# Key stores, the tie decision and six placements in a merged attention loop

### Which function is being tuned?

```python
x = L0_attn_x                               # (8, 512, 256) float32
x = _layernorm(x + attention(x))            # 16 heads of 16, pre-norm, causal,
                                            # relative bias interpolated from 32x32 to 512x512
x = _layernorm(x + experts(x))
# experts: gate = x @ W_gate; the two highest of 8 (ties included) get softmax weights;
#   h = relu(x @ W1[e] + b1[e]); y = h @ W2[e] + b2[e]; (y * mask[..., None]).mean(over e)
```

### What does the change do?

Per half step SyncE issues the store of the split keys directly behind that of the split queries, ahead of its wait for job 10 and of both row loads. GpSimd's `lists` waits first for the count of ties (`po_free`), takes the tie decision, and only then waits for the indices and scatters. In the merged loop six placements change: X_AT, X1_AT and PARTS_AT one job earlier, the last three of STATS_AT three jobs later, MEANS_AT three jobs later. Before the loop TensorE's wait for the low part of the value weights moves from ahead of the first query scores to ahead of the first value projection. Amounts of work are the same.

```diff
--- before.py
+++ after.py
@@ -66,7 +66,7 @@
 V_AT = (9, 11)
 LAST_HEADS_AT = 1
 FIRST_X_AT = (1, 2)
-X_AT = (14, 16)
+X_AT = (13, 15)
 LAST_COLUMNS_AT = 3
 ROWS_AT = (4, 6)
 FIRST_X1_COLUMNS_AT = 19
@@ -78,15 +78,15 @@
 GATE_ROWS_AT = 6
 POSITIONS_AT = 10
 
-X1_AT = (17, 18)
+X1_AT = (16, 17)
 X1_MORE_AT = (0, 1)
 EXPONENTIALS_AT = 10
 
-STATS_AT = (0, 1, 2, 3)
+STATS_AT = (0, 4, 5, 6)
 LAST_HEADS_OUT_AT = 3
 FIRST_PARTS_AT = (3, 4)
-PARTS_AT = (16, 18)
-MEANS_AT = 5
+PARTS_AT = (15, 17)
+MEANS_AT = 8
 ROWS_OUT_AT = (6, 8)
 ROW_STATS_AT = (7, 9)
 ROW_MEANS_AT = 10
@@ -467,13 +467,12 @@
                 if half and one_more:
                     load_x(b + 3)
                 if more:
-                    store_split(b + 1, half, 0)
+                    for a in range(2):
+                        store_split(b + 1, half, a)
                     sp.wait_ge(st_ready, UJOBS * un + UJOBS // 2).then_inc(sp_wait_apart, 1)
-                    stored(b + 1, half, 0)
-                    load_rows(b + 1, half, 0, (0,))
-                    store_split(b + 1, half, 1)
-                    stored(b + 1, half, 1)
-                    load_rows(b + 1, half, 0, (1,))
+                    for a in range(2):
+                        stored(b + 1, half, a)
+                        load_rows(b + 1, half, 0, (a,))
                 if half == 0:
                     load_residual(b, post)
                 if more or half == 0:
@@ -630,11 +629,8 @@
                 pool.wait_ge(pay_ready, p + 1).then_inc(wait_apart, 1)
                 nc.gpsimd.tensor_scalar(tokf[:, :, :], tokf[:, :, :], float(N), None, ALU.add).then_inc(pool_step, 1)
 
-            def lists(p):
-                pool.wait_ge(idx_ready, p + 1).then_inc(wait_apart, 1)
-                for t in range(NT):
-                    for r in range(TOPK):
-                        scatter(t, r, scat)
+            def lists(p, k):
+                pool.wait_ge(po_free, k + 1).then_inc(wait_apart, 1)
                 nc.gpsimd.tensor_tensor(tied[0:1, 2:3], tied[0:1, 2:3], tied[0:1, 1:2], ALU.add).then_inc(pool_step, 1)
                 pool.wait_ge(pool_step, 4 * p + 2).then_inc(wait_apart, 1)
                 nc.gpsimd.tensor_scalar(tied[0:1, 1:2], tied[0:1, 0:1], float(TOPK * N), None, ALU.is_gt
@@ -645,12 +641,16 @@
                 pool.sem_inc(picks_taken, 1)
                 some = pool.value_load(tied_i[0:1, 0:1], min_val=0, max_val=1)
                 earlier = pool.value_load(tied_i[0:1, 1:2], min_val=0, max_val=B)
+                pool.wait_ge(idx_ready, p + 1).then_inc(wait_apart, 1)
                 with pool.If(some > 0):
 
                     for t in range(NT):
                         for r in range(TOPK, RANKS):
                             scatter(t, r, scat_ties)
                     pool.wait_ge(scat_ties, (earlier + 1) * (16 * NT * (RANKS - TOPK))).then_inc(wait_apart, 1)
+                for t in range(NT):
+                    for r in range(TOPK):
+                        scatter(t, r, scat)
 
             pool.sem_inc(newton_step, 1)
             pool.wait_ge(ln_step, LN_STEPS).then_inc(wait_apart, 1)
@@ -685,7 +685,7 @@
                         for a in range(2):
                             split(b + 1, half, a, qk_gen(b, half) + a)
                     if post:
-                        lists(b - 1)
+                        lists(b - 1, po_at(b, post, "pos"))
 
             for half in range(2):
                 step(0, half, False, True, True)
@@ -697,7 +697,7 @@
             for half in range(2):
                 step(B - 1, half, True, False, False)
             prepare_lists(B - 1)
-            lists(B - 1)
+            lists(B - 1, po_last("pos"))
             pool.wait_ge(scat, DMA_SCATTERS * B + 16).then_inc(wait_apart, 1)
 
         @block.scalar
@@ -1431,7 +1431,6 @@
             bias_products(2, wv_s).then_inc(bias_in, 1)
             for h in range(HH, H):
                 rel_product(h)
-            pe.wait_ge(w_low, 6)
             pe.wait_ge(ks_rel[0], 16)
             pe.wait_ge(r_low, H)
             for n in range(UJOBS):
@@ -1440,6 +1439,8 @@
                 query_scores(0, 0, n)
                 if n in V_AFTER:
                     j = V_AFTER.index(n)
+                    if j == 0:
+                        pe.wait_ge(w_low, 6)
                     project_v(j, 6 + j, gen_bank(6 + j))
             transpose_max(0, PROLOGUE_GEN - 1)
             pe.wait_ge(lists_w_in, 48)
```

### What does the profiler show before the change?

One profiled execution on the slowest core, in us unless ns is written; L12 is line 12 of the kernel. 1 busy time (PEld: TensorE's weight loads), 2 busy tenths in 40 slices (PEclk: granted clock), 3 DMA queues, 4 the chain that ended last, 5 costly groups with the idle time before them and its releaser, 6 DMA issues. The chain is left out here.

```text
span 1110.7 us, 23478 instructions
## 1 busy us (share of the span) xinstructions
PE 937.1 (84%) x7449; PEld 795.0 (72%) x7449; DVE 591.7 (53%) x1501; ACT 571.2 (51%) x1137; POOL 474.6 (43%) x688
## 2 busy tenths in 40 slices
PE   5779999898999999898504999999989999999920
PEld 4456776576767677575303999999989999999920
DVE  4765767576776767475323435453554543544424
ACT  3335565554655465456304556565655655655505
POOL 4524143426162543322335454455444455454424
PEclk9789999999999999899856999999999999999975
DMA  6926363644436262633405325242442322222346
GB/s 148 202 88 149 81 170 63 150 116 103 134 92 174 63 165 49 153 96 91 147 12 150 96 45 120 38 119 47 116 109 46 77 48 43 43 47 39 48 103 218
DMA packets 73241, 110.98 MB, mean 100 GB/s; under 512 B 10720, under 2 KB 56224, under 8 KB 69984
## 3 DMA queue, kind: packets, MB, share of 16 engines
q1 hardware_dynamic: 51728, 85.29, 29.4%
q0 software_dynamic: 17296, 20.79, 11.6%
q10 hardware_dynamic: 4160, 4.19, 1.1%
HBM read 67.29 MB, written 40.70 MB: 97 GB/s over the span
## 5 line engine op out<-in xcount | busy, mean ns | idle before, releaser
L925 DVE TENSOR_REDUCE mx<-sm 128x1 f32<-128x512 f32 (+2 forms) x384 | 178.5, 505 | 71.7 <-PE sm L1319 71.0
L764 ACT ACTIVATE probs<-st 128x512 f32<-128x512 f32 x320 | 184.5, 599 | 62.4 <-PE st L1332 53.8
L1797 ACT ACTIVATE hT<-ph,b_s 128x256 f32<-128x256 f32 x296 | 124.7, 475 | 131.1 <-PE ph L1732 130.9
L1746 PE MATMUL py<-w_hi,hT_hi 128*128 128x256 f32 x592 | 170.9, 289 | 15.1 <-issue 12.0
L1865 DVE TENSOR_TENSOR hT_lo<-hT,hT_hi 128x512 fp32r<-128x512 f32 x148 | 102.2, 691 | 148.0 <-ACT hT_hi L1800 148.0
L1732 PE MATMUL ph<-xT_hi,w_hi 128*128 128x256 f32 x592 | 169.4, 286 | 3.0 <-DVE xT_lo L1844 3.0
L1732 PE MATMUL ph<-xT_lo,w_hi 128*128 128x256 f32 x592 | 169.1, 286 | 0.0
L1732 PE MATMUL ph<-xT_hi,w_lo 128*128 128x256 f32 x592 | 169.0, 285 | 0.0
L1746 PE MATMUL py<-w_hi,hT_lo 128*128 128x256 f32 x592 | 168.0, 284 | 0.0
L1746 PE MATMUL py<-w_lo,hT_hi 128*128 128x256 f32 x592 | 167.8, 283 | 0.0
L1683 POOL DMA_INDIRECT acc<-ys,idx_a x80 | 130.6, 1632 | 58.4 <-issue 53.6
(11 more groups left out here) (235 smaller groups left out, 1704.9 us busy)
## 6 DMA issues: line engine op xcount, KB each, us to landing
scratch_qk<-early SPq DMA_DIRECT2D x32, 512.0 KB, 4.4
early<-in_w SPq DMA_DIRECT2D x16, 1024.0 KB, 5.5
qs<-scratch_qk SPq DMA_DIRECT2D x32, 256.0 KB, 3.7
ks<-scratch_qk SPq DMA_DIRECT2D x32, 256.0 KB, 5.3
early<-in_x SPq DMA_DIRECT2D x8, 512.0 KB, 5.3
qs<-scratch_qk SPq DMA_DIRECT2D x32, 128.0 KB, 4.4
ks<-scratch_qk SPq DMA_DIRECT2D x32, 128.0 KB, 4.6
xb<-in_x SPq DMA_DIRECT2D x8, 512.0 KB, 4.8
```

The lines of the kernel that those rows point to most:

```text
L764: nc.scalar.activation(probs[:, q, JOBS * (pair % 2) + j, :], st[n % ST_BANKS][:, :], ACT.Exp).then_inc(st_free, 1)
L925: ins = nc.vector.tensor_reduce(mx[:, 2 * pair + a, t:t + 1], bank[:, at:at + cols], AX.X, ALU.max)
L1746: ins = nc.tensor.matmul(py[h][:, 0:D], lhs[:, f, cols], rhs[e % 2][:, f, :], start=(f == 0 and n == 0), stop=(f == FC - 1 and n == 2))
L1797: nc.scalar.activation(hT[:, f, :], ph[i][:, f % 2, :], ACT.Relu, bias=b1_s[:, e, f:f + 1], scale=1.0).then_inc(h_ready, 1)
```

### How fast was the old version?

| | |
|---|---|
| median time | 1114.6 us |
| profiled execution: its own time | 1112.5 us |
| profiled execution: span | 1110.7 us |
| granted TensorE clock, mean | 0.941 |
| TensorE busy | 937.1 us (84%) |
| TensorE weight load busy | 795.0 us (72%) |
| VectorE busy | 591.7 us (53%) |
| ScalarE busy | 571.2 us (51%) |
| GpSimd busy | 474.6 us (43%) |

### Did it help?

New time over old: 0.9868, so faster.

| | before | after |
|---|---|---|
| median time | 1114.84 us (4 runs, 1114.15 to 1115.65) | 1100.6 us (4 runs, 1097.86 to 1100.98) |
| ratio, 95% interval | | 0.9868 (0.9847 to 0.9889) |
| span of the profiled execution | 1110.7 us | 1096.0 us |
| granted TensorE clock, mean | 0.941 | 0.938 |
| TensorE busy | 937.1 us | 939.1 us |

The change takes 14.2 us off the median. TensorE does the same work in nearly the same busy time; what went is idle time (173.6 us of the span before, 156.9 after). These are TensorE's waits after, whole span, with line, releaser, us in total, times, longest; they answer to the earlier trace rows.

The account below looks back on a forecast made before the run. The prediction took TensorE, over 90% busy in the attention loop, as the bound, with only its idle time to win. Key rows, `oh`, `x` and prologue summed to 16.5 us, less a third 11 net: 1103.5 us, range 1097.5 to 1110.

Parts of the forecast that it names:

- largest step: Key rows at the end of first halves: an earlier key load removes about 9 of TensorE's 10.7 us of waits.
- TensorE's idle time in the loop is what can be won: Attention loop: TensorE is over 90% busy in nearly every slice, so only its remaining idle time can be won.
- the key load start some 5 us earlier: SyncE's queue: keys split near 260, load starting near 264.5 instead of 270.06 us, covering even the longest wait, 4.2 us.
- 3 of them from the moved tie decision: GpSimd: tie decision falls into idle time before the indices come, taking some 3 us off the path to the key splits.
- the largest term: TensorE's waits for key rows, 10.7 us in six: about 9 us go, one wait lying ahead of the loop.
- 3.5 us for `oh`: Attention loop: three row statistics moved behind the heads' normalisation on VectorE remove 3.5 of 4.6 us of waits.
- about 3 us for `x`: Of 11.4 us of waits, 5.9 lie outside the loop; about 3 of the rest go.
- a third of its sum back: Off the 16.5 us: short waits for VectorE's maxima and ScalarE's exponentials reappear once TensorE runs closer, leaving 11 us net.
- The term of about 1 us for the prologue: Before the loop: 3.2 us of waits give about 1, as three score banks then wait for VectorE's maxima.
- the way to a slower kernel: Earlier x columns meet value products and heads; x1 at job 16 delays exponentials 1 us or more per half step, near 1119 us.
- forecast of 11 us net: Whole kernel: 16.5 us of removed TensorE waits less a third, giving 1103.5 us; chance of faster 0.9.

### Why was the prediction right in its time and wrong in its largest step?

The main cause of the measured 14.2 us is that SyncE stores the split keys directly behind the split queries, ahead of its wait for the query store and of the query load. That edit alone, in the kernel before, took it from 1114.67 to 1103.63 us (ratio 0.9907, 0.9876 to 0.9938), and the full change without it measured 1114.34 us against 1113.46, ratio 1.0005 (0.9985 to 1.0024). The placements gave nothing alone and some 5 us on top of the two changes of order (ratio 0.9923 without them, 0.9868 with them and the moved wait of the prologue).

- That TensorE's idle time in the loop is what can be won held: its busy time is 937.1 before and 939.1 us after, and its idle time fell by 16.7 us.
- The prediction let the key load start some 5 us earlier, 3 of them from the moved tie decision, and took this as enough to cover even TensorE's longest wait for the key rows. This step failed. The start itself was nearly right: in batch 3 the load started 28.2 us into the batch before and 23.9 after, 4.3 us earlier. But TensorE went on behind the rows only 1.4 us earlier (1.0 in batch 2). Three things stand between:
  - The split keys were not ready 3 us earlier. With the tie decision ahead of the scatters GpSimd reaches them sooner, and then waits 1.3 us for ScalarE's copy of the projected keys.
  - The answer of the stores is set by the scatters. With the tie decision put back the query store of batch 2 starts at 191.40 us, with it ahead at 188.30, but it is answered at 198.35 and 198.50. It lies behind eight scatters of small packets, and the stores' 2,048-byte packets take up to 4.3 us instead of 0.09. With the scatters left out the longest took 0.36 us, no wait for key rows was left, and attention ended 8.9 us earlier.
  - The key load now runs beside the query load. Its larger part (256 KB) took 5.9, 6.7, 5.6, 4.5 and 4.6 us to land in batches 2 to 6, where it took 3.7 to 4.3 before. No run takes the two loads apart again with the stores together, so this share is read from the trace alone.
- The moved tie decision gave nothing that can be told: the change without it measured 1098.0 us, ratio 0.9851 (0.9818 to 0.9884), the whole change 0.9868 (0.9847 to 0.9889).
- So the largest term, 9 of the 10.7 us of key waits, was mis-sized in its own row: 8.0 us of them remain, with single waits of 4.6, 2.3, 0.2 and 1.0 us in batches 2, 3, 4 and 6. With the store order alone only 3.0 remain. The difference is that the placements bring TensorE to this place 2.8 and 2.4 us earlier in batches 2 and 3, more than the rows gained.
- The prediction added two of TensorE's other waits to that term: 3.5 us for `oh` (the heads that VectorE normalises) and about 3 us for `x` (rows that ScalarE writes). Those waits did go, 4.6 to 0.8 and 11.4 to 6.1 us. But the sum was not one of independent terms. With the placements alone the waits for `oh` and `x` in the loop fell from 8.4 to 0.8 us, the key waits rose from 10.7 to 13.7, TensorE's busy time over most of the loop rose from 370.1 to 376.3 us at a granted clock of 0.97 instead of 0.99, and the kernel took 1114.05 us, ratio 1.0001 (0.998 to 1.0022). With both changes of order and no placements the key waits fell to 2.0 us, the waits for `oh` and `x` stayed at 3.8 and 4.6, and the time was 1105.35 us (1113.46 before). Once TensorE is early, part of what it saves returns as its waiting for the key rows, and part as a slower clock behind that wait.
- The prediction took a third of its sum back, as new waits for VectorE's maxima and ScalarE's exponentials. That was right as a caution and wrong as a cause. Waits for maxima did not grow (6.1 to 5.8 us and, at the transposition, 6.1 to 4.3 us).
- The clock was no term of the sum. Behind the 2.3 us wait of batch 3 the granted clock fell to the lower of its two levels, 1.2 GHz, for a few us (0.72 on average from 266 to 272 us), and TensorE took 58.70 us for the batch's instructions. In the kernel before the wait there was 1.2 us, the clock stayed at 1.00, which is 2.4 GHz, and they took 57.10 us. That is why batch 3 gains next to nothing. In the last stretch of the loop, behind batch 6's key wait of 4.2 us before and 1.0 after, it is the reverse: 55.56 us at 0.96 and 53.19 at 1.00. A shortened wait paid a second time.
- The term of about 1 us for the prologue, from the wait for the value weights' low part moved behind the first query scores, was at most a few tenths. The maxima of the first half end 0.8 us earlier (58.1 to 57.3 us), but 0.5 us of that stood already ahead of the moved wait (TensorE's instructions at 34.48 and 34.01 us), and no run changed the prologue alone.
- What the prediction named as the way to a slower kernel did not come: `x1` one job earlier made no exponential wait long enough to lengthen a batch.

That the forecast of 11 us net came near the measured 14.2 is in part luck: the key waits gave 2.7 us where 9 were counted, the waits for `x` 5.3 where 3 were, and what was taken back went by another way.

The Trainium skill (DMA: Bandwidth & Descriptors, "Anatomy of one DMA — SWDGE (gpsimd) path") says of a DMA issued through GpSimd, as the scatters are, that its semaphore can only rise once the last byte is confirmed landed in the target memory, and that HBM is the heaviest target. For the stores, which go by SyncE's queue, the trace is in line with the first: in the changed kernel the load behind the query store of 512 KB started 10.2 us behind it in batch 2, where single packets took up to 4.3 us, and 4.0 us in batch 5, where none took over 0.2. No run here compares HBM with another target.

### What carries over to other kernels?

When an idle engine waits in turn for several things, find the one that is timed by another engine; waits taken from ahead of it come back in it, or as a slower clock behind it, until its own chain is shortened. Compare TensorE's busy time for the same instructions, and not its waits alone. Issue all independent stores ahead of the first wait for one of them. And before counting on an earlier start of a store or load, look at what is already being written and what now runs beside it: measure from start to landing in the trace, batch by batch, not only from start to start.

### What did the runs show of the hardware?

**Small scattered writes delay a large store that follows.** Eight scatters of 128 entries each moved 2 GB/s over 10 us, and the store 2 us behind them ran 1.2 us at up to 383 GB/s and then some 5 us at 7 to 52. Leaving the scatters out shows them as the cause; so do the second halves of every batch, where no scatter goes ahead and the query store, of the same size, is answered in 2.8 us. In the changed kernel 134 packets of 2,048 bytes took over 0.6 us, all in batches 2, 3 and 6. In the kernel before, where the store came 5.3 us behind the scatters, 3 did. It is not the distance alone: with the same 5.3 us and the key store directly behind the query store 60 did, so the second store takes part once the scatters are there.

The batches differ in how long the scatters' own answers last. The semaphore events that the trace of the changed kernel kept show the last of them at 196.3, 257.9, 318.5, 373.8 and 434.8 us in batches 2 to 6, and the last of the query store's at 198.4, 259.4, 320.1, 375.7 and 437.1, each 1.5 to 2.4 us behind. Batch 4 is among them: no packet there took over 0.5 us, and the store was still answered only after 6 us. In the kernel before, the scatters' last answers came at 322.1 and 381.6 us in batches 4 and 5, ahead of the stores at 322.5 and 383.2, and those were answered in the usual 2.8 us. So a store was late where answers of scatters were still outstanding. By what mechanism, and why these answers take so unequally long, stays open. The Trainium skill (DMA: Bandwidth & Descriptors, "Specifications") gives 512 bytes as the smallest transfer at line rate and says that below it a read-modify-write is made; the scatters' packets have 64 and 4 bytes, and no run here tried larger ones.

**In such a stretch other engines stand still as well.** In the kernel with the tie decision put back, VectorE and ScalarE start nothing until 195.0 us in batch 2, and the profile names no engine of this core as what released them (columns: start, us, engine, line, count, idle before, releaser):

```profile
195.03 2.02 DVE L924 TENSOR_REDUCE mx<-sm 128x1 f32<-128x384 f32 x5 [2.86 <-remote]
```

```profile
195.11 1.57 ACT L763 ACTIVATE probs<-st 128x512 f32<-128x512 f32 x3 [4.35 <-remote]
```
TensorE's 32 value products right behind took 4.50 us where the changed kernel took 2.36: the granted clock was 0.50 from 195 to 201 us, the lower of its two levels, and TensorE had stood idle for 3.5 us. What held the engines was not tested.
